# Embedding gathers and convolution blocks written out as one pipeline, with the row factor taken through DRAM and the residual on VectorE

### Which function is being tuned?

```python
def _layernorm(x, g, b, eps=1e-06):
    mu = jnp.mean(x, axis=-1, keepdims=True)
    var = jnp.mean(jnp.square(x - mu), axis=-1, keepdims=True)
    return (x - mu) * jax.lax.rsqrt(var + eps) * g + b

def _grn(x, w, b):
    g = jnp.sqrt(jnp.sum(x * x, axis=1, keepdims=True))
    norm = g / (jnp.mean(g, axis=-1, keepdims=True) + 1e-06)
    return w * (x * norm) + b + x

def _block(x, cw, cb, lg, lb, W1, B1, gw, gb, W2, B2):
    h = depthwise_conv7(x, cw) + cb          # 7 taps along the sequence
    h = _layernorm(h, lg, lb)
    h = jax.nn.gelu(h @ W1 + B1, approximate=False)   # 128 -> 256
    h = _grn(h, gw, gb)
    return x + h @ W2 + B2                   # 256 -> 128

x = emb_table[tokens] + pos_emb[:t][None]
for i in range(4):
    x = _block(x, ...)
```

### What was edited?

The two stages become one, without the barrier, and the loop is written out in 41 steps. Per step and unit: the taps of a unit are split over two steps (three of unit n, three of unit n-1), so that one drain serves two units; the row factor is transposed by one matmul into 8 x 128, copied by ScalarE, written to DRAM and read back broadcast over the partitions, in place of eight matmuls; VectorE adds bias and residual in one instruction, in place of a ScalarE evacuation and a GpSimd addition; the copy of w1 per pair is gone. The mean over channels has its own PSUM bank. Gathers run three units ahead inside the steps, and use the memory of x2T. Most of the recurrent layer's weights are loaded and prepared inside or behind the steps, and the table in DRAM is filled in the token selection stage. The lags are longer: a unit is in work over seven steps. `there(n)` is true for 0 <= n < 32 and `loaded(n)` for 0 <= n < 8.

```diff
+def token_blocks(nc, k, x, emb, pos, hT, rows, w, d, rec, dr, inv_dram):
...
+        y = s.sb("y", [P, 5, UNIT])
         ysq = s.sb("ysq", [P, 2, UNIT])
+        inv = s.sb("inv", [P, 3, UNIT])
         yn = s.sb("yn", [P, 2, UNIT])
-        gl = s.sb("gl", [P, 2, 2, UNIT])
+        gl = s.sb("gl", [P, 3, 2, UNIT])
...
+        STEPS = range(-3, NALL + 6)
...
+            recurrent["angles_in"](sp)
+            blocks["sync"](sp)
+            for n in range(NALL):
+                sp.wait_ge(S["cp"], n + 1)
+                sp.dma_start(inv_dram[n % 4, :].rearrange("(t p) -> t p", p=P), rsT[:, n % 2, :]).then_inc(s_wr, 16)
+                sp.wait_ge(s_wr, 16 * (n + 1))
+                if n >= 3:
+                    sp.wait_ge(S["norm"], n - 2)
+                sp.dma_start(inv[:, n % 3, :], bc(inv_dram[n % 4, :], 0, P)).then_inc(s_rd[n % 3], 16)
+                recurrent["rest_in"](sp, n - 10)
...
+            def norm(n):
+                if there(n):
+                    dve.wait_ge(s_rd[n % 3], 16 * (n // 3 + 1))
+                    if n >= 2:
+                        dve.wait_ge(S["w1"], n - 1)
+                    dve.tensor_tensor(yn[:, n % 2, :], y[:, n % 5, :], inv[:, n % 3, :], ALU.mult).then_inc(S["norm"], 1)
+            def mean_plus(n):
+                if there(n):
+                    dve.wait_ge(S["gm"], n + 1)
+                    dve.tensor_scalar(gm[:, n % 2, :], ps_gm[:, 0:UB], 1e-6, None, ALU.add)
+            def inverted(n):
+                if there(n):
+                    dve.reciprocal(gm[:, n % 2, :], gm[:, n % 2, :])
+            def scales(n):
+                if there(n):
+                    v = n % 2
+                    if n >= 2:
+                        dve.wait_ge(S["w2s"], n - 1)
                     dve.tensor_tensor(gs[:, v, :, :], g[:, v, :, :], bc(gm[:, v, :], 1, 2), ALU.mult)
                     dve.drain()
                     for h in range(2):
-                        scaled = dve.tensor_scalar(gs[:, v, h, :], gs[:, v, h, :], w["gw"][:, last.l, h:h + 1], 1.0,
-                                                   ALU.mult, ALU.add)
-                    scaled.then_inc(S["sc"], 1)
-                if this.there:
-                    dve.wait_ge(S["mid"], this.n + 1)
-                    taps(this, [t for t in range(KC) if t != mid]).then_inc(S["conv"], 1)
-                if norm.there:
-                    dve.wait_ge(S["inv"], norm.n + 1)
-                    dve.tensor_tensor(yn[:, norm.v, :], y[:, norm.v, :], ps_inv[:, :], ALU.mult)\
-                        .then_inc(S["norm"], 1)
-            steps(dve, step)
+                        last = dve.tensor_scalar(gs[:, v, h, :], gs[:, v, h, :], w["gw"][:, n // NU, h:h + 1], 1.0,
+                                                 ALU.mult, ALU.add)
+                    last.then_inc(S["sc"], 1)
+            def residual(n):
+                if there(n):
+                    dve.wait_ge(S["w2"], n + 1)
+                    dve.scalar_tensor_tensor(unit(n), ps_out[:, :], w["b2"][:, n // NU:n // NU + 1], unit(n), ALU.add, ALU.add)\
+                        .then_inc(S["res"], 1)
+            def step(n):
+                norm(n - 4)
+                tap(n, 0)
+                tap(n - 1, 4)
+                if there(n) or there(n - 1):
+                    dve.drain()
+                tap(n, 1)
+                tap(n - 1, 5)
+                mean_plus(n - 5)
+                if there(n) or there(n - 1) or there(n - 5):
+                    dve.drain()
+                tap(n, 2)
+                tap(n - 1, 6)
+                inverted(n - 5)
+                if there(n) or there(n - 1) or there(n - 5):
+                    dve.drain()
+                scales(n - 5)
+                position(n + 2)
+                residual(n - 6)
+            dve.wait_ge(s_ids, 16)
+            dve.tensor_scalar(idf[:, :], ids[:, :], float(VOCAB_ROWS - 1), None, ALU.min).then_inc(s_idf, 1)
+            dve.wait_ge(s_tr, 1)
+            dve.tensor_copy(idx[:, :], ps_ids).then_inc(s_idx, 1)
+            dve.wait_ge(s_tr, 2)
+            dve.tensor_copy(posT[:, :], ps_pos)
+            recurrent["angles"](dve)
+            recurrent["rotations"](dve)
+            for n in STEPS:
+                step(n)
+                if n == -2:
+                    blocks["gained"](dve)
+                    blocks["folded"](dve)
+                if n == NALL:
+                    recurrent["parts"](dve)
+                if n == NALL + 2:
+                    recurrent["turned"](dve)
+                if n == NALL + 3:
+                    recurrent["products"](dve)
...
+            def deviations(n):
+                if there(n):
+                    act.wait_ge(S["cent"], n + 1)
+                    act.activation(ysq[:, n % 2, :], ps_c[:, :], ACT.Square).then_inc(S["sq"], 1)
+            def variances(n):
+                if there(n):
+                    act.wait_ge(S["stat"], n + 1)
+                    act.activation(st[:, n % 2, :], ps_st[:, 0:UT], ACT.Identity, bias=eps[:, 0:1]).then_inc(S["stc"], 1)
+            def factors(n):
+                if there(n):
+                    act.wait_ge(S["rsT"], n + 1)
+                    if n >= 2:
+                        act.wait_ge(s_wr, 16 * (n - 1))
+                    act.activation(rsT[:, n % 2, :], ps_st[0:UT, P:2 * P], ACT.Copy).then_inc(S["cp"], 1)
...
+            def step(n):
+                middle(n + 1)
+                variances(n - 2)
+                hidden(n - 4, 0, "w0", "gelu0")
+                squares(n - 4, 0)
+                deviations(n - 1)
+                hidden(n - 4, 1, "w1", "gelu1")
+                squares(n - 4, 1)
+                factors(n - 2)
+            recurrent["scalar"](act)
+            act.wait_ge(s_eps, 1)
+            blocks["scalar"](act)
+            for n in STEPS:
+                step(n)
...
+            def factors(n):
+                if there(n):
+                    pool.wait_ge(S["stc"], n + 1)
+                    if n >= 2:
+                        pool.wait_ge(S["rsT"], n - 1)
+                    pool.tensor_tensor(rs[:, n % 2, :], st[:, n % 2, :], k["nhalf"][:, 0:UT], ALU.pow).then_inc(S["rs"], 1)
+            def scaled(n):
+                if there(n):
+                    pool.wait_ge(S["sc"], n + 1)
+                    if n >= 2:
+                        pool.wait_ge(S["w2"], n - 1)
+                    for h in range(2):
+                        last = pool.tensor_tensor(w2s[:, n % 2, h, :, :], bc(w["w2"][:, n // NU, h, :], 1, UB),
+                                                  bc(gs[:, n % 2, h, :], 2, C), ALU.mult)
+                    last.then_inc(S["w2s"], 1)
+            pool.memset(eps[:, :], 1e-6).then_inc(s_eps, 1)
+            pool.wait_ge(s_idx, 1)
+            for n in STEPS:
+                gather(n + 3)
+                norms(n - 5)
+                factors(n - 2)
+                scaled(n - 5)
...
+            def embedded(n):
+                if loaded(n):
+                    pe.wait_ge(s_rows[n], 16 * UT)
+                    if n >= 1:
+                        pe.wait_ge(S["hT"], n)
+                    for t in range(UT):
+                        last = pe.transpose(ps_out[:, t * P:(t + 1) * P], rows[:, n, t, :], k["ident"][:, :])
+                    last.then_inc(S["ps"], 1)
...
-                    pe.wait_ge(S["rs"], this.n + 1)
-                    for t in range(UT):
-                        last = pe.matmul(ps_inv[:, t * P:(t + 1) * P], bc(rs[:, this.v, t:t + 1], 1, P)[:, :, 0],
-                                         k["ident"][:, :], start=True, stop=True)
-                    last.then_inc(S["inv"], 1)
...
+            def factors(n):
+                if there(n):
+                    pe.wait_ge(S["rs"], n + 1)
+                    pe.matmul(ps_st[0:UT, P:2 * P], rs[:, n % 2, :], k["ident"][:, :], start=True, stop=True)\
+                        .then_inc(S["rsT"], 1)
...
+            def narrow(n):
+                if there(n):
+                    pe.wait_ge(S["w2s"], n + 1)
+                    if n == 0:
+                        pe.wait_ge(S["hT"], NU)
+                    else:
+                        pe.wait_ge(S["res"], n)
...
+            def step(n):
+                narrow(n - 6)
+                variances(n - 2)
+                widen(n - 4, 0, "w0")
+                means(n - 5)
+                embedded(n + 2)
+                center(n - 1)
+                widen(n - 4, 1, "w1")
+                factors(n - 2)
+            pe.wait_ge(s_idf, 1)
+            pe.transpose(ps_ids, idf[:, :], k["ident"][0:NT, 0:NT]).then_inc(s_tr, 1)
+            pe.wait_ge(s_pos, 16)
+            pe.transpose(ps_pos[:, 0:P], posr[:, 0, :], k["ident"][:, :])
+            pe.transpose(ps_pos[:, P:SEQ], posr[:, 1, :], k["ident"][:, :]).then_inc(s_tr, 1)
+            for n in STEPS:
+                step(n)
+                if n == -2:
+                    blocks["tensor"](pe)
...
+            sp.wait_ge(s_empty, 1)
```

(187 more changed lines are left out.)

220 lines of the change are left out of this document (83 added, 137 removed).

### Where does the old version spend its time?

The page is one execution under the profiler, slowest core; times in us unless marked ns, Lnnn a source line. Parts: engine busy times, 40 slices in busy tenths (PEclk is TensorE's granted clock), DMA queues, the critical chain, the costliest instruction groups (busy, mean ns, idle before and its releaser), DMA issues. The chain is left out here.

```text
span 1862.5 us, 24054 instructions
## 1 busy us (share of the span) xinstructions
PE 1414.2 (76%) x7660; PEld 1029.6 (55%) x7660; DVE 1094.1 (59%) x2346; ACT 787.9 (42%) x1510; POOL 1033.9 (56%) x764
## 2 busy tenths in 40 slices
PE   2359999999985899486579884677875229999993
PEld 2236666676663444354446663576765217777773
DVE  3268888888853897588823332488887403333331
ACT  0026666666664776231523231344544113333331
POOL 6728888888873222000058886000744746777887
PEclk9669999999997998699779997699988559999997
DMA  8996000000000011300045453010211225554332
GB/s 70 52 141 103 0 0 0 0 0 0 0 0 0 29 51 57 70 1 1 0 109 95 82 95 64 22 35 23 87 47 42 67 72 88 81 82 74 65 59 24
DMA packets 169228, 87.95 MB, mean 47 GB/s; under 512 B 45733, under 2 KB 161730, under 8 KB 169154
## 3 DMA queue, kind: packets, MB, share of 16 engines
q1 hardware_dynamic: 128706, 57.26, 13.7%
q0 software_dynamic: 40448, 29.78, 13.7%
HBM read 41.83 MB, written 47.99 MB: 48 GB/s over the span
## 5 line engine op out<-in xcount | busy, mean ns | idle before, releaser
L339 DVE SCALAR_TENSOR_TENSOR cnx_y<-top_hT,tok_cw,cnx_y 128x1012 f32<-128x1012 f32 (+2 forms) x192 | 282.6, 1472 | 31.9 <-issue 24.1
L2285 POOL DMA_INDIRECT out_dram<-mo_yo,mo_ids x160 | 249.1, 1557 | 93.1 <-issue 50.0
L1804 POOL DMA_INDIRECT table<-att_rows,att_sloti x128 | 128.5, 1004 | 225.0 <-DVE att_rows L2017 186.9
L2300 ACT ACTIVATE mo_hs<-mo_psh,mo_b 128x512 f32<-128x512 f32 x160 | 110.0, 687 | 185.7 <-PE mo_psh L2352 185.7
L1434 POOL DMA_INDIRECT moe_xg<-xrows,top_idx x64 | 62.1, 970 | 175.9 <-POOLq L42 153.6
L2352 PE MATMUL mo_psh<-mo_xT,mo_w 128*128 128x512 f32 x320 | 146.8, 602 | 7.7 <-issue 3.1
L2363 PE MATMUL mo_pso<-mo_w,mo_hs 128*128 128x128 f32 x1280 | 149.6, 275 | 1.0 <-DVE mo_yo L2320 1.0
L2363 PEld LDWEIGHTS mo_pso<-mo_w,mo_hs 128*128 128x128 f32 x1280 | 146.2, 192 | 1.6 <-DVE mo_yo L2320 1.2
L2316 DVE TENSOR_TENSOR mo_yo<-mo_pso,mo_b 128x512 f32<-128x512 f32 x40 | 27.7, 692 | 183.4 <-DMA out_dram<-mo_yo,mo_ids 153.2
L466 PE MATMUL cnx_pswide<-cnx_yn,cnx_w1c 128*128 128x512 f32 x256 | 124.0, 607 | 3.0 <-ACT cnx_gl L398 2.0
L433 POOL TENSOR_TENSOR cnx_w2s<-tok_w,cnx_gs 128x512 f32<-128x512 f32 x64 | 106.0, 1676 | 28.7 <-DVE cnx_gs L358 28.7
(11 more groups left out here) (406 smaller groups left out, 3245.8 us busy)
## 6 DMA issues: line engine op xcount, KB each, us to landing
table<-cnx_empty SPq DMA_DIRECT2D x8, 1370.0 KB, 24.5
mo_xg<-table SPq DMA_DIRECT2D x40, 274.0 KB, 3.0
moe_w<-L_ffn_w_dram SPq DMA_DIRECT2D x32, 256.0 KB, 3.0
ybuf<-lru_ho SPq DMA_DIRECT2D x8, 512.0 KB, 3.2
xrows<-lru_x SPq DMA_DIRECT2D x8, 512.0 KB, 3.3
att_h<-ybuf SPq DMA_DIRECT2D x8, 512.0 KB, 5.5
out_dram<-att_h SPq DMA_DIRECT2D x8, 512.0 KB, 3.3
mo_w<-L_ffn_W_dram SPq DMA_DIRECT2D x16, 256.0 KB, 3.2
```

The lines of the kernel that those rows point to most:

```text
L339: last = dve.scalar_tensor_tensor(dst[:, :, a:b], src[:, :, a + o:b + o], w["cw"][:, i.l, t:t + 1], dst[:, :, a:b], ALU.mult, ALU.add)
L1804: pool.indirect_dma_start(table, bass.IndirectOffsetOnAxis(ap=sloti[:, m % 2, q, t:t + 1], axis=0), rows_out[:, m % 2, t, :], None).then_i ...
L2285: pool.indirect_dma_start(out, bass.IndirectOffsetOnAxis(ap=ids[:, i, t:t + 1], axis=0), yo[:, p.u, t, :], None, bounds_check=T - 1, oob_i ...
L2300: act.activation(hs[:, p.u, m, :], psh[:, m, :], ACT.Gelu, bias=b1[:, p.e, m:m + 1])\
```

### How long did it take before?

| quantity | before |
| --- | --- |
| median time of three runs | 1867.54 us |
| profiled execution, its own time | 1864.3 us |
| its span | 1862.5 us |
| PE / DVE / ACT / POOL busy, share of span | 76% / 59% / 42% / 56% |
| PE busy, 200 to 500 us | 95.66, 95.42 and 96.24 of each 100 us |
| DVE busy, same stretches | 86.14, 86.36 and 87.33 |
| POOL busy, same stretches | 89.09, 88.95 and 88.72 |
| granted TensorE clock there | 1.00 |
| taps on DVE (L339) | 192 x 1472 ns |

### What was expected?

It took a 16.1 us loop through GpSimd's w2s as the bound: blocks end near 103 + 27 x 16.1 + 47 + 9 = 594 us against about 570, some 5 us come back, net about 16 us slower: 1882 us, range 1815 to 1925.

### Did it help?

The kernel now needs 0.61% more time.

The changed kernel takes 1879.95 us in the median of 12 runs (1871.14 to 1882.86), against 1868.18 us before (12 runs, 1862.02 to 1871.42). The ratio is 1.0061, 95% interval 1.0044 to 1.0079: slower by 0.6%, or 11.8 us. The profiled execution has a span of 1880.2 us, against 1862.5 us.

What follows compares the result with a forecast made beforehand.

Steps and rivals of the forecast that it cites:

- engine work would allow 13.2 us a step: Interleaved block steps: the pace if engine work were all that counts, with TensorE about 11.9 us and VectorE near 13.
- The loop, as forecast: Block steps, mean to next mean: mean_plus, taps, scales, w2s, narrow, variances, half of widen; 16.1 us a step, over 27 steps.
- 7.95 + part of 0.8: TensorE's narrow, variances, means and first half of widen, 7.95 us; some 0.8 us of handing over on both sides of w2s.
- 4.0 plus handing over: VectorE from mean_plus to the scales: mean_plus, two taps of 1.3 us, the reciprocal and two drains, 4.0 us.
- named its fall only as a risk: TensorE in the steps: a clock falling in its new idle time would push the time up; no size or separate chance.
- Eight matmuls less: Row factor on TensorE: its eight matmuls, 1.95 us, go, so TensorE's work falls to about 11.9 us a pass.
- 1812 us if it alone set the pace: Block steps, strongest other side: products and taps overlap better, VectorE alone sets 13.3 us; faster by over 0.5% had chance 0.33.
- The head: Start of the blocks: taps begin near 45 us, not 101.25; gathers at 10.6 us a unit put first scales near 103.
- over a step of slack: Row factor's trip through DRAM, written and read back: said to have over a step of slack.
- The table fill: Table in DRAM: its fill moves to a stretch where the DMA engines idle, and costs nothing.
- 24 us later less 5: End of the blocks near 594 us against about 570 before, some 5 us coming back; written as net about 16 slower.
- 5 us back from the barrier and the recurrent layer's weights: Outside the block steps: some 5 us come back from the barrier and the recurrent layer's weights.

### Why was the prediction right, and where it was off?

**The main cause.** The kernel is 11.8 us slower because its 28 steady steps take 15.30 us instead of 13.58, although no engine is full. Two VectorE taps stand between mean_plus (VectorE's first instruction on a new channel mean of the response norm) and everything that leads to the next such mean: TensorE, which needs the taps to center, and GpSimd, which needs the scales behind them for w2s, both wait for them, and TensorE's matmuls ahead of the next mean wait in turn. With the same two taps moved ahead of mean_plus, and one drain more, the kernel took 1777.8 us instead of 1880.0, and a step 11.97 us. This order cost 102 us; without it the change gains 88.4 us on the kernel before.

**The loop, as forecast.** The prediction said that engine work would allow 13.2 us a step, but that a loop from the mean over mean_plus, two taps, scales, w2s, narrow, variances and first widen to the next mean would take 16.1 us, and so make the kernel slower. The loop is there. At full clock it takes 14.34 us, so three terms were too large: from narrow to the mean, with its handing over, 7.60 us against 7.95 + part of 0.8 (durations of matmuls that overlap were added, where starts should be subtracted), mean_plus to the start of w2s 3.56 against 4.0 plus handing over, and w2s 3.14 against 3.35.

**One branch of two.** The prediction named GpSimd's w2s as a needed link. It is one of two branches of equal length: the other goes from the taps over center, second widen and the factor transpose, all on TensorE. They ended at 367.22 and 367.27 us in a step at full clock; in a step at the lower clock w2s was ready 1.71 us early. With one of the two w2s products left out, w2s was ready 1.77 us early and a step still took 14.30 us. With the scales put ahead of the taps, w2s was ready sooner after mean_plus (5.14 us against 6.70), center started later (4.29 us against 2.76), and the kernel was slower, 1946.3 us. The two taps are in both branches, which is why moving them ahead of mean_plus is what pays.

**The clock, underrated.** The prediction left TensorE's clock at full and named its fall only as a risk. The granted clock of the steady stretch went from 1.00, with TensorE 96% busy, to 0.91 to 0.93 with 80 to 83% busy. There are two levels, 2.4 and 1.2 GHz; right behind the idle 2.8 us of a step of 16.00 us center and the second widen took 2.41 and 2.92 us from start to start instead of 1.82 and 1.81 in a step at full clock. It cost 26.8 us over the 28 steps, by the step lengths. With five unused matmuls in that idle stretch the clock was 1.00, the 28 steps were 25.5 us shorter, nearly all steps took 14.34 us, and the kernel 1850.1 us. So the loop at 14.34 us and the clock at 0.96 us a step made 15.30, and the 16.1 of the prediction came near it by two errors of opposite sign. The Trainium skill (TensorE: Matmul & The Clock Gate, What's actually happening) says that a clock gate is set by how busy the engine has been recently. The trace agrees: more matmuls, with no other change, brought 0.93 back to 1.00.

**Eight matmuls less were no gain.** TensorE was the bound before, and the change took 1.95 us a pass from it. With a loop of 14.34 us TensorE has idle time in each step anyway, and in that idle time the clock fell. With the taps first a step is 1.6 us under the old pace of 13.58, and TensorE 95% busy again. No run puts the eight matmuls back, so what they alone are worth is not measured.

**VectorE was not the bound.** The prediction put VectorE's own work near 13 us with the residual, and gave 1812 us if it alone set the pace. That bound was too high: with the taps first the whole step, residual included, takes 11.97 us. (The forecast's own terms would give 1882 - 27 x (16.1 - 13.3) = 1806 us for that case, and both figures lie below its range, which starts at 1815.) In the changed kernel, where GpSimd no longer adds in SBUF, VectorE's taps average 1383 ns instead of 1472, and the product of the scales takes 0.17 us, where it had averaged 0.95 us. No run shows the additions alone as the reason; but less GpSimd work on SBUF does make taps faster: with one of the two w2s products left out, groups of four taps took 5.00 us instead of 5.79.

**The head.** Taps were forecast to begin near 45 us and did at 46.39, against 101.25 before. The prediction reckoned that the gathers, at 10.6 us a unit, would let the first scales come near 103 us. They came at 118.3, behind a first mean_plus at 114.83. The step that failed is that the prediction gave the trip through DRAM over a step of slack everywhere. In steady steps that holds: VectorE never waits there for a row factor. Among the gathers it does not:

```profile
76.80 0.36 SPq L236 DMA_DIRECT2D inv<-cnx_rsT  x1
...
84.71 0.35 SPq L240 DMA_DIRECT2D cnx_inv<-inv  x1
...
91.12 1.23 DVE L267 TENSOR_TENSOR cnx_yn<-cnx_y,cnx_inv 128x1024 f32<-128x1024 f32 x1 [8.25 <-DMA cnx_inv<-inv]
...
114.83 0.16 DVE L272 TENSOR_SCALAR cnx_gm<-cnx_psgm 128x4 f32<-128x4 f32 x1 [7.67 <-PE cnx_psgm L515]
```

These rows are from the timeline of the changed kernel's first part. The queue could issue the read back (L240) only 7.9 us after the write (L236), the read took 6.4 us more to land where the median of all 32 is 3.8, and the first product with it waited 8.25 us. That is about half of the 15.3 us by which the scales are late. TensorE's clock was low there too, 0.73 from 60 to 115 us, and center took 3.62 us at 61.11 us against 1.98 later; no run shows how much that cost the head. Counted to the first scales the head won 21.2 us (139.5 us before), where 103 us would have been 36.5.

**The end and the rest.** The last three steps and the way out won 12.1 us. The table fill was said to cost nothing; the stage that holds it is 0.1 to 1.1 us longer in the five traces. Blocks were to end near 594 us and ended at 582.6; the prediction's own terms, 24 us later less 5, gave 19 us and it wrote 16, and 14.5 in its time. The forecast of 1882 us against 1880 measured was right in cause and sign. That it came within 2 us is luck: from the first scales on it gave 482 us to the 31 steps that took 456.6, and it set the head 15.3 us too early; and it counted on 5 us back from the barrier and the recurrent layer's weights, where the profiled executions lost 5.7 us behind the blocks.

### What carries over to other kernels?

When stages of several units are interleaved on in-order engines, write down for each step the way from one point round to the same point of the next step, across all engines, and compare it with the fullest engine. Work of another unit that stands inside that way, between an engine's receipt and its answer, is paid in full even if the engine has time to spare; move it to where the engine waits anyway. If TensorE is left idle by such a loop, count the lower clock as well: subtract the starts of equal matmuls in several steps, and look for steps of two or three discrete lengths.

### What did the runs show of the hardware that was not expected?

- More matmuls made the kernel faster: 2.4 us of unused matmuls a step took it from 1880.0 to 1850.1 us.
- The same idle time does not always lower the clock. Waits of 2.8 us lay in steps of 14.35 us (up to 363.28 us) and of 16.00 us (up to 347.28 us). Why the clock fell in one and not in the other no run shows.
- A write to DRAM and the issue of its read back lie 1.2 us apart in 29 of 32 cases (issues at 339.41 and 340.65 us), but 7.9 and 5.3 us in the two among the gathers.
- VectorE's taps and GpSimd's product on SBUF slow each other: with the taps behind the scales two taps took 3.24 us and two products 3.97 us, where the changed kernel has 2.47 us for the taps with GpSimd idle, and 3.14 us for the products. Of those two, the first runs beside the residual, which reads PSUM, and takes 1.04 us, as the lone product does when one is left out; the second starts at 365.1 us beside VectorE's product with the row factor in SBUF, and takes 2.14 us.
